# The kernel quarters' cast, the four roundings and the lead of the measuring of x put in other steps

**Trace summary.** How to read it: one execution, slowest core, us unless ns; L and a number is a source line. 1 busy time by engine, 2 the same in 40 slices (tenths; PEclk the granted TensorE clock), 3 DMA queues, 4 the chain that set the end, 5 groups by cost and what they waited for, 6 DMA issues and landing times.

```text
span 420.4 us, 6528 instructions
## 1 busy us (share of the span) xinstructions
PE 399.4 (95%) x1884; PEld 187.5 (45%) x1884; DVE 336.4 (80%) x510; ACT 333.8 (79%) x544; POOL 321.9 (77%) x402
## 2 busy tenths in 40 slices
PE   2999997999999999999999999999999999999991
PEld 2754443444444444444444444444444444444441
DVE  4696798888888888877787778777877778978985
ACT  3685788799888889888878888888888889979560
POOL 5484678899999998887787778788877786876642
PEclk9999999999999999999999999999999999999998
DMA  8955157598999999999989899999999999999744
GB/s 221 282 173 119 59 100 150 151 187 187 184 247 163 202 245 196 223 191 227 193 200 194 184 199 177 220 193 204 194 203 167 218 180 208 196 190 199 148 101 100
DMA packets 174260, 77.54 MB, mean 184 GB/s; under 512 B 98956, under 2 KB 165004, under 8 KB 174220
## 3 DMA queue, kind: packets, MB, share of 16 engines
q1 hardware_dynamic: 173136, 76.56, 90.1%
q10 hardware_dynamic: 1084, 0.53, 0.5%
HBM read 36.18 MB, written 16.78 MB: 126 GB/s over the span
## 4 chain that ended last, share of the span: by engine, by line
PE 77%; POOL 8%; DVE 7%; ACT 2%; issue 2%; DMA 1%; ACTq 1%; POOLq 0%; DVEq 0%
PE py L976 12%; PE pz L964 11%; PE pz L958 11%; PE pz L959 11%; PE ph L958 11%; PE ph L964 11%; PE ph L959 11%; POOL kq L469 2%; DVE w_natural L800 2%; POOL xn L455 1%; DMA bias_row<-in_L_ffn_bias_dram 1%; POOL rstd L443 1%; POOL a L483 1%; DVE x_again L735 1%; DVE stats L688 1%
## 5 line engine op out<-in xcount | busy, mean ns | idle before, releaser
L958 PE MATMUL ph<-x_hi,w_hi 128*128 128x512 f16 (+1 forms) x264 | 97.8, 373 | 4.3 <-DVE b L786 4.3
L959 PE MATMUL pz<-x_hi,w_lo 128*128 128x512 f16 (+1 forms) x260 | 98.1, 378 | 0.0
L958 PE MATMUL pz<-x_hi,w_hi 128*128 128x512 f16 (+1 forms) x260 | 98.1, 378 | 0.0
L959 PE MATMUL ph<-x_hi,w_lo 128*128 128x512 f16 (+1 forms) x264 | 97.7, 373 | 0.0
L476 POOL TENSOR_TENSOR out_sb<-out_sb,x_again 128x512 f32<-128x512 f32 x56 | 91.4, 1635 | 6.6 <-DMA x_again<-in_L_attn_x_dram 2.5
L744 DVE TENSOR_TENSOR n_lo<-xn,n_hi 128x512 f16<-128x512 f32 x60 | 44.8, 746 | 46.4 <-ACT n_hi L550 46.3
L443 POOL TENSOR_TENSOR rstd<-var_eps,minus_half 128x1 f32<-128x1 f32 (+1 forms) x63 | 76.8, 1220 | 5.3 <-POOL minus_mean L440 0.2
L609 ACT ACTIVATE z<-pz,cols,unscale 128x512 f32<-128x512 f32 x64 | 49.3, 770 | 32.0 <-PE pz L964 32.0
L483 POOL TENSOR_SCALAR a<-one_minus_z 128x512 f32<-128x512 f32 x64 | 39.8, 621 | 39.5 <-ACT one_minus_z L614 37.4
L964 PE MATMUL pz<-x_lo,w_hi 128*128 128x512 f16 (+1 forms) x260 | 66.3, 378 | 0.0
L964 PE MATMUL ph<-x_lo,w_hi 128*128 128x512 f16 (+1 forms) x264 | 66.0, 373 | 0.0
(11 more groups left out here) (85 smaller groups left out, 492.3 us busy)
## 6 DMA issues: line engine op xcount, KB each, us to landing
x_ring<-in_L_attn_x_dram SPq DMA_DIRECT2D x14, 1024.0 KB, 6.0
x_again<-in_L_attn_x_dram SPq DMA_DIRECT2D x56, 256.0 KB, 4.8
out_dram<-out_sb SPq DMA_DIRECT2D x56, 256.0 KB, 4.6
x_ring<-in_L_attn_x_dram SPq DMA_DIRECT2D x16, 256.0 KB, 6.5
out_dram<-x_ring SPq DMA_DIRECT2D x4, 256.0 KB, 4.1
out_dram<-out_sb SPq DMA_DIRECT2D x6, 128.0 KB, 2.6
w_natural<-in_L_attn_Wz_dram SPq DMA_DIRECT2D x8, 64.0 KB, 3.8
w_natural<-in_L_attn_Wz_dram SPq DMA_DIRECT2D x4, 128.0 KB, 4.4
```

The lines of the kernel that those rows point to most:

```text
L958: pe.matmul(dst, w_hi[:, w, kb, cut], x_hi[:, slot, tiles, kb], start=(kb == 0), stop=False)
L959: pe.matmul(dst, w_lo[:, w, kb, cut], x_hi[:, slot, tiles, kb], start=False, stop=False)
```

**Timings so far.**

| | us |
|---|---|
| median of 3 runs | 421.69 (421.08 to 422.62) |
| the profiled execution's own time | 422.21 |
| its span in the profile | 420.4 |
| PE busy | 399.4 (95%) |
| DVE busy | 336.4 (80%) |
| ACT busy | 333.8 (79%) |
| POOL busy | 321.9 (77%) |

**Computes.**

```python
def attn(x, Wz, bz, Wh, bh):                     # x is the layer-normed input
    z = sigmoid(einsum('btd,ed->bte', x, Wz) + bz)
    h_tilde = einsum('btd,ed->bte', x, Wh) + bh
    log_a = log(1.0 - z + 1e-08)
    return parallel_scan_affine(log_a, z * h_tilde)   # h_t = a_t * h_(t-1) + b_t along t

def ffn(x, kernel, input_scale, kernel_scale, bias):
    x_q = (x.astype(bfloat16) / input_scale).astype(float8_e4m3fn)
    k_q = (kernel / kernel_scale).astype(float8_e4m3fn)
    return (dot(x_q, k_q) * (input_scale * kernel_scale)).astype(bfloat16) + bias

xn = layernorm(x)                                # x: 4 x 2048 x 512, float32
out = x + attn(xn, Wz, bz, Wh, bh) + ffn(xn, kernel, input_scale, kernel_scale, bias)
```

**Modification.** GpSimd casts a kernel quarter in the step after the one in which VectorE rounds it, right after that step's `gate` and `add_x`, and no longer at the end of the same step. The four roundings stand in steps 3, 4, 6 and 7, before in 4, 5, 6 and 7. The measuring and normalising of x runs eight steps ahead instead of seven, with one more tile ahead of the loop, and the fp8 rounding of tiles 4 to 13 is spread over more steps. The first quarter is scaled ahead of the loop, and the six small operations on the two scales stand earlier in VectorE's list. No operation is added or removed.

```diff
--- before.py
+++ after.py
@@ -59,12 +59,12 @@
     BACK_STEP = {k: s for s in range(STEPS) for k in backs(s)}
 
 
-    FIRST_STATS = {3: (9, 10)}
-    FIRST_LOW = {3: (8,), 4: (9, 10)}
-    FIRST_ROUND = {4: (0, 1), 5: (2, 3), 6: (4, 5), 7: (6, 7, 8)}
+    FIRST_STATS = {3: (10,), 4: (11, 12)}
+    FIRST_LOW = {3: (8, 9), 4: (10,)}
+    FIRST_ROUND = {3: (), 4: (0, 1), 5: (2, 3), 6: (4,), 7: (5,), 8: (6, 7), 9: (8,), 10: (9, 10), 11: (11,), 12: (12, 13)}
 
     def stats_at(s):
-        return FIRST_STATS[s] if s in FIRST_STATS else range(s + 7, min(s + 8, TILES))
+        return FIRST_STATS[s] if s in FIRST_STATS else range(s + 8, min(s + 9, TILES))
 
     def low_at(s):
         return FIRST_LOW[s] if s in FIRST_LOW else range(s + 6, min(s + 7, TILES))
@@ -78,12 +78,12 @@
 
 
     LAST_BACK = [BACK_STEP[g * EB + EB - 1] for g in range(G)]
-    Q_STEP = [6, 8] + [LAST_BACK[g - 2] + 1 for g in range(2, G)]
+    Q_STEP = [6, 10] + [LAST_BACK[g - 2] + 1 for g in range(2, G)]
     STORE_STEP = [LAST_BACK[g] + 2 for g in range(G - 1)]
-    AGAIN_STEP = [7, 10] + [LAST_BACK[g - 2] + 3 for g in range(2, G - 2)] + [50, 54]
-
-    KERNEL_SCALE = {3: 0, 4: 1, 5: 2, 6: 3}
-    KERNEL_ROUND = {4: 0, 5: 1, 6: 2, 7: 3}
+    AGAIN_STEP = [7, 11] + [LAST_BACK[g - 2] + 3 for g in range(2, G - 2)] + [50, 54]
+
+    KERNEL_SCALE = {3: 1, 5: 2, 6: 3}
+    KERNEL_ROUND = {3: 0, 4: 1, 6: 2, 7: 3}
 
     with ExitStack() as ctx:
         def sb(name, shape, dt):
@@ -502,14 +502,15 @@
             tile(7)
             gate(2)
             tile(8)
+            tile(9)
             for s in range(EB - 1, STEPS):
                 gate(s)
                 for k in backs(s - 1):
                     add_x(k)
+                if s - 1 in KERNEL_ROUND:
+                    cast_kernel(KERNEL_ROUND[s - 1])
                 for t in stats_at(s):
                     tile(t)
-                if s in KERNEL_ROUND:
-                    cast_kernel(KERNEL_ROUND[s])
                 if s == LAST:
                     for k in backs(s)[:-1]:
                         add_x(k)
@@ -647,6 +648,7 @@
             high_part(7)
             gate(2)
             split_w(1, 3)
+            scale_kernel(0)
             to_bf(5)
             for s in range(EB - 1, STEPS):
                 gate(s)
@@ -869,6 +871,13 @@
             dve.wait_ge(setup, count[0])
             scale_bh(0)
             measure(5)
+            dve.wait_ge(scales_loaded, 2 * 16)
+            v.tensor_scalar(s_scaled[:, 0:1], scales[:, 0:1], XN_SCALE, None, ALU.mult)
+            v.tensor_tensor(s_square[:], scales[:, 0:1], scales[:, 0:1], ALU.mult)
+            chain(v.tensor_copy(s_scaled[:, 1:2], scales[:, 1:2]))
+            v.reciprocal(s_inverse[:], s_scaled[:])
+            v.tensor_tensor(s_product[:], scales[:, 0:1], scales[:, 1:2], ALU.mult).then_inc(scales_ready, 1)
+            chain(v.tensor_scalar(is_safe[:], s_square[:], SAFE_S_IN_SQUARED, None, ALU.is_ge))
             scale_rows(2)
             scale_bh(1)
             split_w_lo(0, 1)
@@ -888,18 +897,12 @@
             split_w_lo(0, 3)
             scale_bh(3)
             low_part(6)
+            measure(8)
             gate(2)
             split_w_lo(1, 3)
             low_part(7)
             scan(2)
-            measure(8)
-            dve.wait_ge(scales_loaded, 2 * 16)
-            v.tensor_scalar(s_scaled[:, 0:1], scales[:, 0:1], XN_SCALE, None, ALU.mult)
-            v.tensor_tensor(s_square[:], scales[:, 0:1], scales[:, 0:1], ALU.mult)
-            chain(v.tensor_copy(s_scaled[:, 1:2], scales[:, 1:2]))
-            v.reciprocal(s_inverse[:], s_scaled[:])
-            v.tensor_tensor(s_product[:], scales[:, 0:1], scales[:, 1:2], ALU.mult).then_inc(scales_ready, 1)
-            chain(v.tensor_scalar(is_safe[:], s_square[:], SAFE_S_IN_SQUARED, None, ALU.is_ge))
+            measure(9)
             safe = v.value_load(is_safe[0:1, 0:1], min_val=0, max_val=1)
             for s in range(EB - 1, STEPS):
                 to_measure, to_split = stats_at(s), low_at(s)
```

**After the run.** The kernel needs nearly the same time, 0.39% less.

| | before | after |
|---|---|---|
| median, us (7 runs each) | 421.19 (420.60 to 422.62) | 419.53 (418.77 to 420.88) |
| ratio | | 0.9961, 95% interval 0.9943 to 0.9978 |
| span of the profiled execution, us | 420.4 | 417.7 |
| PE busy, us | 399.4 | 397.5 |
| DVE busy, us | 336.4 | 355.4 |

The account below looks back on a forecast made before the run. The prediction took TensorE to set the end, held up 4.3 us by a loop through GpSimd's cast: 421.7 - 4.3 + 0.6 us of remaining waits for b = 418.0 us, between 416.8 and 420.2.

Parts of the forecast that it names:

- TensorE sets the end: TensorE is busy without a gap from 20 us to the last steps, except 4.3 us idle between 50 and 90 us.
- The loop of 7.13 us through the cast: Steps 4 to 7: scan, rounding, GpSimd's cast, next a, next scan; 7.13 us a step, of which TensorE needs about 5.9.
- Nearly all of the 4.3 us comes back: TensorE's idle time between 50 and 90 us was expected back, less about 0.6 us, giving 418.0 us.
- 0.6 us of short waits for b: Steps 8 to 10: TensorE was still expected to wait about 0.6 us in all for b.
- VectorE's list at 6.5 us: VectorE's work in a step with a rounding, a little over the 5.9 us that TensorE needs.
- the freed step 5: Step 5 has no rounding after the change, offered as relief for VectorE's 6.5 us list; no separate size given.
- the likeliest case: Whole kernel: faster by over 0.5%, chance 0.80, with 418.0 us predicted.
- The rounding of step 3: VectorE's rounding in step 3 was said to fall where TensorE is not yet waiting; no separate size given.
- The strongest way to the other side: GpSimd's step 4, two tiles, cast and a, some 9 us, makes b 3 us or more late; about 422 us.
- More than 4.3 us can't come back: Upper limit on the gain: TensorE has no other gap before the end than the 4.3 us.

**Why the prediction was right in direction and too large in size.**

The main cause of the measured outcome: casting a kernel quarter after the next step's a, and no longer ahead of it, takes the cast out of the loop of scan, rounding, cast and a, and so shortens TensorE's waits for b. That move alone, made in the kernel before, took 419.28 us (ratio 0.9957, wait for b 2.5 us instead of 4.3); the whole change took 419.53 us (0.9961). The rest of the change added nothing to it that these runs can tell. So the move is enough for the gain; it is not the only way to a part of it, as the second point says.

- *TensorE sets the end and loses 4.3 us between 50 and 90 us, nowhere else until the end.* Right. Over nine kernels the median less TensorE's waits stays at 416.6 to 417.4 us. (The step of TensorE, put at 5.9 us, is 6.04 us by the starts of its matmuls; VectorE's is then 0.5 us longer and not 0.6.)
- *The loop of 7.13 us through the cast is what makes b late, and the change takes the cast out of it.* Right as to the mechanism, by the run of the cast alone. But it is not the only way to shorten the wait: with the cast put back and the rest of the change kept the kernel took 420.28 us, ratio 0.9974, and the wait for b was 1.4 us, no longer than the 1.8 us of the whole change. What it had more were waits for the turned x, the high and low parts of x that DMA transposes bring to TensorE (1.8 us instead of 0.9), and its interval overlaps that of the whole change. The roundings' steps alone gave 420.67 us, with an interval that reaches 1. Moved together with the longer lead and the rest they helped although each quarter's cast still held up a; why is open, as the lead, the spread of the fp8 rounding of x and the earlier scaling were not tried alone.
- *Nearly all of the 4.3 us comes back, less 0.6 us of short waits for b.* This term was mis-sized. 1.8 us were left, 1.40 and 0.40 us in steps 9 and 10. Once the cast is out of the loop, the engines' own lists set the step: with a cast and a tile in it, GpSimd's step took 6.6 us without any idle time when the cast alone was moved, against 5.2 us of TensorE in steps without the projection `py` and 6.0 us with one. VectorE's step with a rounding took 6.6 us too: 0.16 us of it idle in that run, none in the changed kernel from 63.4 us to past 80 us. Which of the two lists would be the limit by itself these runs do not tell. The forecast had VectorE's list at 6.5 us and thought that the freed step 5 would absorb it; but there VectorE idled 0.43 us for a high part of x and 1.16 us for the late a, so that step still took 5.9 us, and for GpSimd there was no such sum in the likeliest case.
- *The rounding of step 3 falls where TensorE does not wait, and step 5 without one helps.* The first half is right, as TensorE waits for no b before 68.5 us; the second is wrong for the changed kernel. With the roundings put back into steps 4 to 7 and all else changed, the waits were 1.7 us instead of 2.7 and the time 418.82 us, no slower. The first cast then falls into step 5 and not into step 4, where GpSimd already has two tiles: its step 4 took 7.5 us instead of 11.0.
- *The strongest way to the other side: GpSimd's step 4, some 9 us, makes b late.* It came true in part. The step took 11.0 us, 1.3 us of it waiting for the rounding, and VectorE idled 0.60 and 1.16 us for a before the next two scans; it cost some of the gain and not all of it. Taking a tile out of that step did not help: the wait for b fell to 1.3 us, but tile 12 and the tiles after it were normalised a step later, the turned low part of x for steps 12 to 15 came 1.8 us late, and the kernel took 421.30 us.
- *More than 4.3 us can't come back, as TensorE has no other gap.* True, but a gap that is not in a profile can appear. TensorE reached step 16, the first of group 4, earlier, and the turned x was not there: 0.9 us, left out of the sum. The high parts were ready 5 us before the transpose was issued, but SyncE's queue had the store of group 0 ahead of it. With that store one step later the wait was 0 and the kernel took 418.51 us (0.9936; the interval overlaps that of the changed kernel).

In numbers: forecast 4.3 - 0.6 = 3.7 us; profile 4.3 - 1.8 - 0.9 = 1.6 us; medians 1.66 us. The time lies inside the forecast range, but the gain is under 0.5%, and not over it as the likeliest case had it. That the time came as near as 1.5 us is in part luck: the sum started from a median of 421.7 us of three runs, and from the 421.2 us of seven it would have given 417.5 us, 2.0 us off.

**What to carry to other kernels.**

A loop through several engines hides the length of each engine's own list: before a gain from breaking it is written down, add up every engine's list for the busiest step, by durations that hold while the other engines run, and take the longest as the new step. Then ask of each transfer that feeds the critical engine how early it lands, and what stands ahead of it in its queue, since an engine that comes earlier by more than that margin waits there instead. Parts of a change that each relieve the same wait do not add: one of them alone gave all the gain here.

**What the runs showed of the hardware.**

GpSimd and VectorE stretch each other's operations, and in these rows the one that started second pays. Before the change the scan started first, at 92.22 us, and took 1.28 us; GpSimd's `rstd`, 0.55 us where it ran undisturbed, took 1.47. VectorE's and GpSimd's timelines of the kernel before:

```profile
92.22 1.28 DVE L800 TENSOR_TENSOR_SCAN h_first<-a,w_natural,b 128x512 f32<-128x512 f32 x1
```

```profile
92.38 1.47 POOL L443 TENSOR_TENSOR rstd<-var_eps,minus_half 128x1 f32<-128x1 f32 x1
```

After the change GpSimd's addition of x starts 0.19 us ahead of the scan and takes 1.27 us, and the scan takes 2.17:

```profile
81.68 2.17 DVE L802 TENSOR_TENSOR_SCAN w_natural<-a,w_natural,b 128x512 f32<-128x512 f32 x1
```

```profile
81.49 1.27 POOL L476 TENSOR_TENSOR out_sb<-out_sb,x_again 128x512 f32<-128x512 f32 x1
82.84 0.98 POOL L438 TENSOR_SCALAR var_eps<-moments 128x1 f32<-128x1 f32 x1
```

That is why VectorE's busy time grew by 19 us with no operation added: its scans of 128x512 took 103.7 us in all instead of 84.2. Past 120 us this cost no time, as from 120 to 200 us TensorE has no gap in either kernel. The Trainium skill, page "SBUF — State Buffer", section "Who interferes with whom", says that a VectorE instruction with two SBUF inputs contends with a GpSimd instruction that reads SBUF, and that the one that issues first holds the shared ports while the other blocks. The trace agrees: a and b are such inputs, and the short `var_eps`, 0.19 us where it ran undisturbed, ended with the scan.

The profiled execution of the kernel before also began its first full projection 1.2 us later than that of the changed kernel (22.72 against 21.51 us): its first projections took 0.42 us a matmul until 17 us, those of the changed kernel 0.27, at a granted clock of 1.00 (2.4 GHz) from 10 to 20 us in both. The run with the cast alone moved, whose work up to there is the same as before, began at 21.30 us, so this is not the change; what it is stays open.
